# Windowed attention before a mixture of experts on one core: one folded projection for the scores, paired windows per product, gate logits beside the rows

### What does this kernel compute?

```python
# attention, x: (8, 128, 32, 32), windows of 64 tokens
h = layernorm over channels (x)
q, k, v = wq h + bq, wk h + bk, wv h + bv       # per pixel, 128 -> 128
a = softmax(q k^T / sqrt(128))                  # 64 x 64 in each window
x = x + wo (a v) + bo
# mixture of experts, t: (8, 1024, 128)
n = layernorm(t)
top_vals, top_idx = top_k(n @ wg, 2)            # 16 experts
w = softmax(top_vals)
t = t + sum over the two experts e of w_e * ((silu(n @ w0[e]) * (n @ w1[e])) @ wo[e])   # 128 -> 256 -> 128
```

### What was edited?

The scores are now computed from one projection: the query and key weights are multiplied together once at the start, with the scale and the biases folded in, so each chunk has one 512-column projection, and the scores are taken against the normalised tokens (to which 1.0 is added as they leave PSUM). The transposed probabilities of two windows are written into the diagonal blocks of a 128 x 128 tile whose other blocks are zeroed once, so that four products of 128 rows replace eight of 64. The weights of the gate logits stand beside the matrix that takes off the mean, so one product of 144 columns gives the rows and the logits of a tile. The residual is added in one instruction for each chunk, and the maxima come out negated. The pipeline has three periods fewer, and what is left of the last chunk and the last two batches is written out behind it; the last batch is counted by VectorE. Half of the empty tiles are written from ScalarE's queue. Token numbers within a chunk are counted so that the sums of one partition lie together in DRAM.

```diff
@@ -17,7 +17,7 @@
 CHUNK = TPC * P
-XAT, TOK, G1, RS, YAT = 2, P + 2, P + 3, P + 4, P + 5
+TOK, G1, RS, XAT, YAT = 2, 3, 4, 5, P + 5
 ROW1 = P + 5
 ROW2 = 2 * P + 3
...
         ident = sb("ident", [P, P])
-        less_mean = sb("less_mean", [P, P])
-        wgc = sb("wgc", [P, E])
+        to_row = sb("to_row", [P, P + E])
+        less_mean, wgc = to_row[:, 0:P], to_row[:, P:P + E]
...
         iota_t = sb("iota_t", [E, TL])
         iota_r = sb("iota_r", [1, TL])
         raw = sb("raw", [P, 4, P])
-        wqT = sb("wqT", [P, P])
-        wkT = sb("wkT", [P, P])
+        wkb = sb("wkb", [P, P])
+        wqk = sb("wqk", [P, P])
...
-        pT = sb("pT", [P, 2, 2, P])
...
+        pT = sb("pT", [P, 2, TPC, 2, P // 2])
...
+        rows = sb("rows", [P, RB, TB, ROW1 + E])
...
-        Y = (XNT, Q)
+        Y = K
         S = PT = SP_[:, 0:2 * P]
-        LG = SP_[:, 2 * P:2 * P + TPC * E].rearrange("p (j e) -> p j e", j=TPC)
+        T3 = T[:, 0:3 * XL].rearrange("p (j c) -> p j c", j=3)
+        TL4 = SP_[:, 2 * P:2 * P + XL]
         R = VO[:, 0:2 * TB * E].rearrange("p (k j e) -> p k j e", k=2, j=TB)
...
-        FIRST, PERIODS = -2, NCH + 4
+        FIRST, PERIODS = -2, NCH + 1
+        LAST = NBAT - 1
...
             sp.wait_ge(end_ok, 1)
             at = [sp.alloc_register(f"end_of_expert{e}") for e in range(E)]
             sp.load(at, end_i[0:1, 0, :])
-            for e in range(E):
+            for e in range(E // 2):
                 r = sp.snap(at[e], min_val=e * CAP, max_val=e * CAP + CAP - P)
                 sp.dma_start(xs1_dram[bass.ds(r, P), :], pad1_dram[e * P:(e + 1) * P, :]).then_inc(pads1_in, 16)
             sp.load(at, end_i[0:1, 1, :])
...
-            sp.wait_ge(pads1_in, (E + 1) * 16)
+            sp.wait_ge(pads1_in, (E // 2 + 1) * 16)
+            sp.wait_ge(pads1b_in, E // 2 * 16)
...
-            s_v = s_dram[0:N, :].rearrange("(n j p) d -> p n j d", j=TPC, p=P)
+            s_v = s_dram[0:N, :].rearrange("(n p j) d -> p n j d", j=TPC, p=P)
             for n in range(NCH):
                 past(sp, ot_ps, n - TAIL + 1)
                 sp.dma_start(s_in[:, n % TAIL, :, :], s_v[:, n, :, :]).then_inc(s_got[n % TAIL], 16)
...
+            make(pool.memset(pT[:, :, :, :, :], 0.0))
...
-            count(token[:, :], [[P, NT]], per_partition=1)
+            count(token[:, :].rearrange("p (n j) -> p n j", j=TPC), [[CHUNK, NCH], [1, TPC]], per_partition=TPC)
...
             for m in range(NBAT):
                 b = m % RB
...
+                if m < LAST:
...
                 past(pool, sc[b], m // RB * TB * 16)
                 pool.tensor_copy(rows[:, b, :, TOK:TOK + 1].bitcast(I32),
                                  token[:, m * TB:(m + 1) * TB].unsqueeze(2)).then_inc(tok_ok, 1)
                 pool.wait_ge(tok_ok, m + 1)
                 pool.wait_ge(rows_ok, 2 * m + 2)
+                pool.wait_ge(last_ok, 2 * m + 2)
                 pool.wait_ge(pay_ok, m + 1)
...
-                for n in range(3):
-                    pe.transpose(Q[:, tiles[n]], raw[:, n, :], ident[:, :])
+                pe.transpose(Q[:, tiles[2]], raw[:, 2, :], ident[:, :])
...
                 pe.wait_ge(wt_ok, 1)
                 pe.matmul(K[:, 0:P], raw[:, 3, :], woT[:, :], start=True, stop=True)
-                pe.matmul(K[:, P:P + 1], woT[:, :], bcols[:, 2:3], start=True, stop=True)
+                pe.matmul(K[:, P:P + 1], woT[:, :], fix[:, 3:4], start=True, stop=True)
+                pe.matmul(K[:, P + 1:P + 2], wkb[:, :], fix[:, 5:6], start=True, stop=True)
+                pe.matmul(K[:, 3 * P:4 * P], raw[:, 0, :], wkb[:, :], start=True, stop=True)
                 pe.wait_ge(wg_in, 16)
                 pe.matmul(K[:, 2 * P:2 * P + E], ones_f[:, :], wg_sb[:, :], start=True, stop=True).then_inc(wvo_ps, 1)
...
             def queries(n):
                 if live(n):
                     pe.wait_ge(xnt_ok, n + 1)
-                    past(pe, x2_ok, 2 * (n - 1))
-                    pe.matmul(Q[:, :], wqT[:, :], xnT[:, n % 2, :], start=True, stop=True).then_inc(q_ps, 1)
-            def keys(n):
-                if live(n):
-                    pe.wait_ge(xnt_ok, n + 1)
-                    past(pe, k_ok, n)
-                    pe.matmul(K[:, :], wkT[:, :], xnT[:, n % 2, :], start=True, stop=True).then_inc(k_ps, 1)
+                    past(pe, q_ok, n)
+                    pe.matmul(Q[:, :], wqk[:, :], xnT[:, n % 2, :], start=True, stop=True).then_inc(q_ps, 1)
...
                             mm = pe.matmul(S[a * 64:a * 64 + 64, s * P + w * 64:s * P + w * 64 + 64],
-                                           q_sb[:, n % 2, t], k_sb[:, n % 2, t], start=True, stop=True)
+                                           q_sb[:, n % 2, t], xnT[:, n % 2, t], start=True, stop=True)
                     mm.then_inc(s_ps, 1)
...
                 if live(n):
                     pe.wait_ge(pt_ok, n + 1)
                     pe.wait_ge(vo_ok, n + 1)
-                    for w in range(2):
-                        if w == 0:
-                            pe.wait_ge(xnt_ok, min(n + 2, NCH))
-                        else:
-                            pe.wait_ge(q_ok, min(n + 2, NCH))
-                        for j in range(TPC):
-                            s, a = divmod(j, 2)
-                            k = slice(w * 64, w * 64 + 64)
-                            mm = pe.matmul(by_image(Y[w][:, 0:2 * P])[:, :, j, :],
-                                           vo_sb[k, n % 2, j, :],
-                                           pT[k, n % 2, s, a * 64:a * 64 + 64].rearrange("p (h k) -> p h k", k=WS),
-                                           start=True, stop=True)
-                        mm.then_inc(y_ps, 1)
+                    past(pe, x2_ok, n)
+                    for j in range(TPC):
+                        mm = pe.matmul(by_image(Y[:, :])[:, :, j, :], vo_sb[:, n % 2, j, :],
+                                       pT[:, n % 2, j, :, :].rearrange("p w (h k) -> p (w h) k", k=WS),
+                                       start=True, stop=True)
+                    mm.then_inc(y_ps, 1)
             def new_rows(n):
                 if live(n):
                     past(pe, rows_ok, n)
-                    for j in range(TPC):
-                        if j % 2 == 0:
-                            pe.wait_ge(x2_ok, 2 * n + j // 2 + 1)
-                        mm = pe.matmul(T[:, tiles[j]], tokens(n, j), less_mean[:, :], start=True, stop=True)
+                    pe.wait_ge(x2_ok, n + 1)
+                    for j in range(3):
+                        mm = pe.matmul(T3[:, j, :], tokens(n, j), to_row[:, :], start=True, stop=True)
                     mm.then_inc(t_ps, 1)
...
-            def gate_logits(n):
+            def last_rows(n):
                 if live(n):
                     pe.wait_ge(exp_ok, min(n + 2, NCH))
                     pe.wait_ge(pt_ok, n + 1)
-                    for j in range(TPC):
-                        mm = pe.matmul(LG[:, j, :], tokens(n, j), wgc[:, :], start=True, stop=True)
-                    mm.then_inc(lg_ps, 1)
+                    pe.matmul(TL4, tokens(n, 3), to_row[:, :], start=True, stop=True).then_inc(last_ps, 1)
...
@@ -559,6 +552,10 @@
                     pe.wait_ge(made_s, CONST1)
                     pe.wait_ge(less_ok, 1)
                 period(i)
+            new_rows(NCH - 1)
+            last_rows(NCH - 1)
+            ranks(LAST - 1)
+            ranks(LAST)
...
-                    act.copy(rows[:, m % RB, n % 2 * TPC:n % 2 * TPC + TPC, XAT:XAT + P],
-                             T[:, :].rearrange("p (j c) -> p j c", j=TPC)).then_inc(rows_ok, 1)
...
-            def keep_gates(n):
+                    act.copy(rows[:, m % RB, n % 2 * TPC:n % 2 * TPC + 3, XAT:XAT + XL], T3).then_inc(rows_ok, 1)
+            def keep_last(n):
                 if live(n):
                     m = n // 2
-                    act.wait_ge(lg_ps, n + 1)
-                    past(act, lg_used, m - 1)
-                    act.copy(lg[:, m % 2, n % 2 * TPC:n % 2 * TPC + TPC, :], LG).then_inc(lg_ok, 1)
+                    act.wait_ge(last_ps, n + 1)
+                    past(act, sc[m % RB], m // RB * TB * 16)
+                    act.copy(rows[:, m % RB, n % 2 * TPC + 3, XAT:XAT + XL], TL4).then_inc(last_ok, 1)
...
+                    past(act, s_ps, n - 1)
+                    act.activation(xnT[:, n % 2, :].rearrange("c (g h k) -> c g h k", g=TPC, k=WS),
+                                   by_image(XNT[:, :]).rearrange("c h g k -> c g h k"), ACT.Identity,
+                                   bias=1.0).then_inc(xnt_ok, 1)
...
+                    for w in range(2):
+                        k = slice(w * 64, w * 64 + 64)
+                        ins = act.copy(pT[k, n % 2, :, w, :], PT[k, :].rearrange("p (j q) -> p j q", j=TPC))
+                    ins.then_inc(pt_ok, 1)
...
-            def keep_keys(n):
-                if live(n):
-                    act.wait_ge(k_ps, n + 1)
```

(153 more changed lines are left out.)

14 lines of the change are left out of this document (2 added, 12 removed).

### What did one profiled run look like?

How to read it: one execution, slowest core, us unless ns; L and a number is a source line. 1 busy time by engine, 2 the same in 40 slices (tenths; PEclk the granted TensorE clock), 3 DMA queues, 4 the chain that set the end, 5 groups by cost and what they waited for, 6 DMA issues and landing times.

```text
span 480.8 us, 9906 instructions
## 1 busy us (share of the span) xinstructions
PE 410.4 (85%) x2860; PEld 341.2 (71%) x2860; DVE 310.9 (65%) x1096; ACT 261.7 (54%) x762; POOL 264.8 (55%) x318
## 2 busy tenths in 40 slices
PE   3798899999999711499999999958999999999364
PEld 3477778787878600388888888846888888888242
DVE  1378988888898832166666666634666666666243
ACT  3365577676766310166666666634666666666000
POOL 5059915547556677056666666651666676666200
PEclk9997799999999655599999999987999999999755
DMA  7999978011001114336666445325454454442497
GB/s 246 370 314 191 181 117 287 28 33 46 29 25 41 45 47 108 95 110 185 179 181 170 135 138 139 120 90 138 136 132 139 123 147 141 137 136 68 131 333 257
DMA packets 62267, 68.13 MB, mean 142 GB/s; under 512 B 7556, under 2 KB 52488, under 8 KB 61912
## 3 DMA queue, kind: packets, MB, share of 16 engines
q1 hardware_dynamic: 51248, 43.13, 37.0%
q0 software_dynamic: 8368, 20.03, 11.8%
q10 hardware_dynamic: 2600, 4.33, 2.4%
HBM read 37.03 MB, written 36.65 MB: 153 GB/s over the span
## 4 chain that ended last, share of the span: by engine, by line
PE 77%; DMA 7%; DVE 6%; SPq 3%; POOL 2%; issue 2%; ACT 2%; POOLq 0%; ACTq 0%; DVEq 0%
PE bank L602 8%; PE bank L599 8%; PE bank L600 8%; PE bank L615 7%; PE bank L616 7%; PE bank L498 5%; DMA late<-token_sums 4%; PE bank L591 4%; PE bank L608 4%; PE bank L607 4%; PE bank L511 3%; PE bank L449 3%; PE bank L443 3%; PE bank L456 3%; PE bank L520 2%
## 5 line engine op out<-in xcount | busy, mean ns | idle before, releaser
L1034 DVE SCALAR_TENSOR_TENSOR hid<-bank,late,sil 128x256 f32<-128x256 f32 x158 | 76.5, 484 | 75.2 <-ACT sil L761 74.7
L393 POOL DMA_INDIRECT rows_second<-late x79 | 76.4, 967 | 54.1 <-DVE late L1043 52.8
L397 POOL DMA_INDIRECT token_sums<-late x79 | 76.5, 968 | 50.6 <-DVE late L1045 47.9
L761 ACT ACTIVATE sil<-bank,late 128x256 f32<-128x256 f32 x158 | 75.0, 475 | 46.3 <-PE bank L602 46.3
L385 POOL DMA_INDIRECT rows_first<-rows,slot x64 | 64.5, 1007 | 43.0 <-ACT rows L661 25.2
L599 PE MATMUL bank<-w_hi,x_hi 128*128 x158 | 77.1, 488 | 0.0
L767 ACT COPY hT<-bank 128x256 f32<-128x256 f32 x158 | 58.9, 373 | 31.9 <-PE bank L608 31.3
L615 PEld LDWEIGHTS bank<-w_sb,hT 128*128 128x128 f32 x316 | 47.7, 188 | 29.2 <-issue 28.9
L602 PE MATMUL bank<-w_hi,x_lo 128*128 x158 | 63.8, 404 | 0.0
L615 PE MATMUL bank<-w_sb,hT 128*128 x316 | 61.6, 276 | 2.2 <-ACT hT L767 2.2
L600 PE MATMUL bank<-w,x_hi 128*128 x158 | 63.4, 401 | 0.0
(11 more groups left out here) (146 smaller groups left out, 776.3 us busy)
## 6 DMA issues: line engine op xcount, KB each, us to landing
late<-rows_second SPq DMA_DIRECT2D x79, 129.5 KB, 2.2
late<-rows_first SPq DMA_DIRECT2D x79, 66.5 KB, 2.3
w<-in_L_ffn_w SPq DMA_DIRECT2D x2, 2048.0 KB, 20.7
late<-token_sums SPq DMA_DIRECT2D x16, 256.0 KB, 4.7
out<-x_sb ACTq DMA_DIRECT2D x16, 256.0 KB, 4.3
rows_second<-nobody_second SPq DMA_DIRECT2D x16, 129.5 KB
nobody_first<-late SPq DMA_DIRECT2D x1, 2061.5 KB, 19.2
x_sb<-in_x SPq DMA_DIRECT2D x1, 2048.0 KB, 12.5
```

Of the source, the lines that this page charges most:

```text
L393: pool.indirect_dma_start(out=xs2_dram, out_offset=bass.IndirectOffsetOnAxis(ap=xg[:, u, 0:1].bitcast(I32), axis=0), in_=xg[:, u, XAT:XAT ...
L397: pool.indirect_dma_start(out=s_dram, out_offset=bass.IndirectOffsetOnAxis(ap=xg[:, u, TOK:TOK + 1].bitcast(I32), axis=0), in_=xg[:, u, YA ...
L761: act.activation(sil[:, t % 2, :], bank[2 + t % 2][:, 0:M], ACT.Silu, scale=xg[:, t % XRING, RS:RS + 1]).then_inc(sil_ok, 1)
L1034: dve.scalar_tensor_tensor(out=hid[:, t % 2, :], in0=bank[2 + t % 2][:, M:2 * M], scalar=xg[:, t % XRING, RS:RS + 1], in1=sil[:, t % 2, :] ...
```

### How long did it take before?

| what | value |
|---|---|
| median of 3 runs | 483.79 us (482.46 to 484.82) |
| the profiled execution: its own time | 482.61 us |
| its span | 480.8 us |
| busy in the span: TensorE, VectorE, ScalarE, GpSimd | 410.4, 310.9, 261.7, 264.8 us |
| mean granted TensorE clock | 0.898 of full speed |
| transfers of the token sums at the end | 16 of 256 KB, 4.7 us each to landing |

### What did the forecast say?

The prediction took TensorE to bound steady attention before, and VectorE or a ring after, at 7.2 to 7.6 us a period. Gains of about 10, 3, 7 and 1 to 2 us made about 21 us: 463 us, range 452 to 474.

### What happened to the run time?

New time over old: 0.9674, so faster.

The changed kernel takes 467.15 us (median of 10 runs, 465.3 to 470.01) where the kernel before took 483.13 us (10 runs): a ratio of 0.9674, with a 95% interval of 0.9646 to 0.9702, so it is 16 us faster.

The account below looks back on a forecast made before the run.

Parts of the forecast that it names:

- the 21 us of the sum: Whole kernel: gains of about 10, some 3, 7 and 1 to 2 us, together about 21 us.
- TensorE's saving: Steady attention: TensorE loses 2.5 us of work a period, 40 us over 16 chunks, not all of it expected to show.
- VectorE, or a ring: Steady attention: VectorE, or the ring from maxima through exponents, division and transpose to scores, holds a period at 7.2 to 7.6 us.
- The steady periods: Attention after the first periods: twelve steady periods at 7.2 to 7.6 us instead of about 8.3 give about 10 us.
- The first periods: Attention while GpSimd splits the expert weights: VectorE is already the slow engine, so these periods give some 3 us.
- The way to the expert tiles: Behind attention: counting on VectorE and two queues leave GpSimd's last two scatters, some 10 us each, as bound; 7 us gained.
- The sums: End of the kernel: longer pieces in the final sums may give 1 to 2 us.
- The strongest way to the other side: Attention: TensorE granted 1.2 GHz, 5.8 us a chunk becomes 11.6, about 512 us; chance of slower by over 0.5%: 0.04.

### Why was the prediction right, and where its steps missed?

**The main cause.** The kernel got 16 us faster because TensorE, which had held every steady attention period at 8.27 us, was relieved until a ring of waits through ScalarE's copy of each chunk's last tile of rows held the period at 7.67 us (attention gave 7.2 us), because the counts of the last batch no longer waited for GpSimd and the empty tiles went out on two queues (the way to the expert tiles gave 4.9 us; with both undone 4.1 us came back), and because the end of the kernel was about 3 us shorter, for a reason that is not settled. The forecast was 463 us within 452 to 474 us, and 467.15 us was measured. The direction and the order of the parts were right; several sizes, and the limit that took over, were not. The terms for attention and for the way behind it all came out smaller than forecast and the end larger, so the 21 us of the sum were 5 too many. The range was wide enough for that, and the number alone says little for the mechanism.

**TensorE's saving, mostly lost as forecast.** The prediction counted 2.5 us less for TensorE in each period, 40 us in all, and let about 13 us of it show. TensorE's busy time fell from 24.00 to 19.99 of 24 us, that is from 8.27 to about 6.4 us a period (19.99 / 24 x 7.67), so 1.9 us were saved and 0.60 us shown. The forecast of 5.8 us of work left was too low: one reason is that the products with the values, at 1.16 us, kept more than half of their 1.5 to 1.9 us. They went from 16 instructions of 64 columns to 8 of 128, so the columns, 1,024 a chunk, did not become fewer. That the rest lies idle was shown directly: a 512-column projection put back into each period left the period at 7.65 us and took away the 5.0 us that TensorE had waited for the division between 84 and 132 us. So in steady attention the TensorE time of the key projection was worth nothing once the other cuts were made.

**What holds the period now: the step that missed.** The prediction expected VectorE, or a ring (a chain of waits that closes on itself once a period) from the maxima through exponents, division and transposes back to the scores, at 7.2 to 7.6 us. It is a ring with the division and the transposes on it, but not the maxima; what sets it is a copy that the forecast did not count and that came with the change. The last of a chunk's four tiles of rows now goes with its logits through a PSUM bank of its own; ScalarE copies it behind the copy of the values, and VectorE's statistics of it stand ahead of the division of the probabilities, on which TensorE's transposes, ScalarE's copies and seeds and VectorE's roots all wait in turn. From the roots the chain reaches the next copy of a last row in one period through the residual add and TensorE, in the other through ScalarE's normalised tiles and exponents. In the kernel before, one copy took all four tiles of rows and stood ahead of the copy of the values, and VectorE did not wait for it between 84 and 132 us. No run put the fourth tile back into that copy, so that the split made the ring is read from the traces and the code. With the maxima left out VectorE had 1 us in 24 less to do, and the period stayed at 7.64 us; with the division moved ahead of the statistics, the same work in another order, it fell to 7.42 us, and the chain of waits ran on VectorE alone. So VectorE's own work lies 0.23 us behind the ring, within the span that the prediction gave for it. With both edits the period was 7.24 us. These are periods of one trace each; the timed runs are too wide apart to show 0.23 us a period.

The Trainium skill, in Perfetto Trace Analysis, section Identifying the Most-Contended Engine, advises to find the engine with the highest occupancy and to work on that one first. By that rule it would be VectorE, 92% busy; here the trace does not agree, as work taken off VectorE gave nothing until the ring through three engines was loosened.

**The steady periods: 10 us forecast for twelve, 6.6 us measured** in the eleven between the maxima of chunks 4 and 15. A period of 7.67 us, just above the forecast span, accounts for it.

**The first periods: 3 us forecast, 0.7 us measured,** and 0.7 to 1.4 us in the three traces that share the changed attention. The prediction took VectorE to be the limit while GpSimd splits the expert weights, and credited the work taken off it. VectorE's busy time did fall, from 21.43 to 17.06 us between 36 and 60 us, but new waits took its place. The waits of VectorE in that stretch, changed kernel:

```profile
DVE st L943 <- ACT rows L665: 4.3, 2, 2.1
...
DVE st L943 <- ACT rows L658: 0.7, 2, 0.6
```

The first is the copy of the last row, as in the ring, and before the change no statistics waited in that stretch. TensorE still counts there too: the projection put back brought the residual add of chunk 3 at 64.73 us, against 62.19 to 62.93 us in those three traces. With the division moved ahead the maxima of chunk 4 began at 62.59 us, against 62.85 to 63.59 us in those three traces, so how much of the missing 2 us is the ring's stays open. The clock is 0.72 in this stretch both before and after, so part of TensorE's share of the ring runs at the lower of the two levels (1.2 GHz) there.

**The way to the expert tiles: 7 us forecast, 4.9 us measured.** That GpSimd's scatters would become the limit was right, and so was their length: the last two batches took 10.4 and 9.9 us, one scatter each 1.27 us. The 7 us were put down without a sum, and what the account behind them left out is when these batches can begin. GpSimd was still scattering the batch before them until 160.04 us and then counted the first of the two, so they began at 162.09 us, 8 us after the last attention product, and 2.45 us passed from the last issue at 181.44 us until it had landed. The last scatter was issued 9.1 us earlier than before the change (190.50 us): attention accounts for 7.5 us of it, by which the third batch from the end began earlier, and the count of the last batch that GpSimd no longer makes for most of the rest. With GpSimd counting and one queue again, the first read came at 189.35 instead of 185.27 us, behind the empty tiles.

**The sums: 1 to 2 us forecast, 3.1 us between the two profiles.** With the old numbering alone put back the stage took 30.2 us, against 26.1 to 29.3 us in six traces with the new one, but the whole kernel only about 1.5 us more, which the intervals don't separate. One execution with the new numbering needed nearly as long as those with the old. The share of this part is not settled.

**The strongest way to the other side** was a fall of TensorE's clock to 1.2 GHz in attention, for about 512 us. It did not happen: the granted clock was 1.00 from 60 to 132 us, with TensorE 82 to 85% busy.

### What carries over to other kernels?

When one engine is full and much is taken off it, ask which loop closes next, and follow it from one period to the same instruction in the next; an engine that is 92% busy need not be that loop. Splitting one result over two buffers puts a second copy on the path of whatever reads both: where such a read stands ahead of a critical instruction on the same engine, the new copy can become critical too. Work on which several engines wait belongs ahead of work that is needed later; here that order gave 0.23 us a period in the trace.

### What did the runs show of the hardware?

While GpSimd splits the weights, some small VectorE instructions take as long as one of GpSimd's. From the timeline of the changed kernel (start us, us, engine, line, operation), first in that stage, beside GpSimd's subtraction, then in the steady one:

```profile
46.09 1.26 POOL L366 TENSOR_TENSOR w<-w,w_hi 128x512 fp32r<-128x512 f32 x1
46.12 1.25 DVE L954 SCALAR_TENSOR_TENSOR ch<-ch 128x8 f32<-128x8 f32 x1
...
47.30 0.15 DVE L956 SCALAR_TENSOR_TENSOR ch<-ch,eps 128x8 f32<-128x8 f32 x1
...
91.06 0.15 DVE L954 SCALAR_TENSOR_TENSOR ch<-ch 128x8 f32<-128x8 f32 x1
```

The same 8 columns take 0.15 us in the steady stage and 1.25 us beside GpSimd, whose subtractions take 1.28 us in the mean there. Not every one is held up: the next instruction, which reads two inputs as well and begins as the subtraction ends, took 0.15 us. The reductions of the probabilities, with one input, keep their length (0.42 us there, 0.40 us in the steady stage). The Trainium skill's GPSIMD Engine Reference, section Specifications, says that GpSimd shares its SBUF interfaces with VectorE and contends with VectorE instructions that have two SBUF inputs or run in a 2-port mode; this trace agrees for instructions with two inputs, with 1.25 against 0.15 us.
